# The first sample's normalising and transposing placed ahead of the masks, the folded columns and the weights' remainders

### What does this kernel compute?

```python
h = jnp.maximum(_layernorm(x, axis=-1), 0.0)
x = x + _L0_gnn_ref(h, adj, L0_gnn_W, L0_gnn_a)

def _L0_gnn_ref(inp, adj, W, a):
    h = jnp.matmul(inp, W)
    e_src = jnp.einsum('bnf,f->bn', h, a[:OUT_F, 0])
    e_dst = jnp.einsum('bnf,f->bn', h, a[OUT_F:, 0])
    e = jax.nn.leaky_relu(e_src[:, :, None] + e_dst[:, None, :], negative_slope=ALPHA)
    e = jnp.where(adj[None, :, :] == 0, NEG_INF, e)
    return jax.nn.relu(jnp.matmul(jax.nn.softmax(e, axis=-1), h))
```

### What was edited?

The masks and the folds of "first" no longer open VectorE's program; they become a function hung in front of the first sample's `norm_low`, so that its `stats` and `normalise` come ahead of them. On ScalarE the rounding of "up" moves from before the first `turn` to before the first `project`. On GpSimd the remainders of "first" move from before the first `rstd` to before the second one, with those of "up".

```diff
--- before.py
+++ after.py
@@ -433,7 +433,7 @@
             run(POOL, {"rstd": rstd_, "hid_low": hid_low_, "finish": finish, "finish_full": finish_full,
                        "down_low": down_low_, "beta": beta_,
                        "out": out},
-                {("rstd", 0): remainders("first"), ("rstd", 1): remainders("up"), ("hid_low", 0): remainders("full"),
+                {("rstd", 1): remainders("first", "up"), ("hid_low", 0): remainders("full"),
                  ("finish_full", 0): remainders("down", "gats"), ("rstd", 2): remainders("heads")})
 
         @block.scalar
@@ -570,19 +570,11 @@
                         "exps": exps, "turn_probs": turn_probs, "mix": mix, "mix_full": mix_full, "rows": rows_,
                         "down": down, "qk": qk, "scores": scores, "turn_heads": turn_heads, "spread_inv": spread_inv,
                         "turn_inv": turn_inv},
-                {("turn", 0): rounding("first", "up"), ("turn", 1): rounding("full"), ("rows", 0): rounding("down", "gats"),
+                {("turn", 0): rounding("first"), ("project", 0): rounding("up"), ("turn", 1): rounding("full"), ("rows", 0): rounding("down", "gats"),
                  ("mix_full", 0): rounding("heads")})
 
         @block.vector
         def _(dve):
-            dve.wait_ge(*all_of("first"))
-            by_tile = setup_adj.rearrange("p t (q u) -> p t u q", u=T)
-            for t in range(T):
-                for mask, test, value in ((mask_zero, ALU.is_equal, MASKED), (mask_neg, ALU.is_le, MASKED),
-                                          (mask_far, ALU.is_equal, -MASKED)):
-                    dve.tensor_scalar(mask[:, t, :].rearrange("p (u q) -> p u q", u=T), by_tile[:, t], 0.0, value,
-                                      test, ALU.mult).then_inc(s_masks, 1)
-
             folds = [0]
 
             def fold(junk, w, a, to):
@@ -619,8 +611,16 @@
                 dve.wait_ge(*all_of("gats"))
                 fold_gats(1, 2)
 
-            fold_gats(0)
-            assert folds[0] == FOLDS["first"]
+            def masks_and_folds():
+                dve.wait_ge(*all_of("first"))
+                by_tile = setup_adj.rearrange("p t (q u) -> p t u q", u=T)
+                for t in range(T):
+                    for mask, test, value in ((mask_zero, ALU.is_equal, MASKED), (mask_neg, ALU.is_le, MASKED),
+                                              (mask_far, ALU.is_equal, -MASKED)):
+                        dve.tensor_scalar(mask[:, t, :].rearrange("p (u q) -> p u q", u=T), by_tile[:, t], 0.0, value,
+                                          test, ALU.mult).then_inc(s_masks, 1)
+                fold_gats(0)
+                assert folds[0] == FOLDS["first"]
 
             def norm_low_(l, s, n, before):
 
@@ -805,7 +805,7 @@
                       "qk_low": qk_low, "hid_low": hid_low_, "down_low": down_low_, "rows_low": rows_low, "probs_low": probs_low_,
                       "values": values, "scores": scores, "head_inv": head_inv_, "mix_heads": mix_heads,
                       "out_project": out_project},
-                {("hid_low", 0): fold_full, ("finish_full", 0): fold_rest})
+                {("norm_low", 0): masks_and_folds, ("hid_low", 0): fold_full, ("finish_full", 0): fold_rest})
 
         @block.tensor
         def _(pe):
```

### What does the profiler show before the change?

The page is one execution under the profiler, slowest core; times in us unless marked ns, Lnnn a source line. Parts: engine busy times, 40 slices in busy tenths (PEclk is TensorE's granted clock), DMA queues, the critical chain, the costliest instruction groups (busy, mean ns, idle before and its releaser), DMA issues.

```text
span 2874.8 us, 58709 instructions
## 1 busy us (share of the span) xinstructions
PE 2711.0 (94%) x20992; PEld 2480.1 (86%) x20992; DVE 2512.7 (87%) x8054; ACT 2324.6 (81%) x6156; POOL 1032.9 (36%) x1298
## 2 busy tenths in 40 slices
PE   4899999999999999999999999999999999999996
PEld 3788888888888888888888888888888888888884
DVE  5789899899899899899899899899899899898884
ACT  3688888888888888888888888888888888888883
POOL 2333333333333333333333333333333333333332
PEclk7999999999999999999999999999999999999998
DMA  3000000000000000000000000000000000000000
GB/s 114 1 9 13 12 16 12 12 16 11 13 16 10 15 16 9 16 16 9 16 16 9 16 16 9 16 16 9 16 16 9 16 16 9 16 16 5 8 9 11
DMA packets 24594, 43.34 MB, mean 15 GB/s; under 512 B 3696, under 2 KB 6512, under 8 KB 24304
## 3 DMA queue, kind: packets, MB, share of 16 engines
q1 hardware_dynamic: 24304, 39.60, 4.2%
HBM read 22.81 MB, written 16.78 MB: 14 GB/s over the span
## 4 chain that ended last, share of the span: by engine, by line
PE 68%; DVE 28%; ACT 2%; issue 1%; POOL 1%; DMA 0%; POOLq 0%; SPq 0%; DVEq 0%
PE banks L830 13%; PE banks L824 12%; PE banks L825 12%; PE banks L817 12%; PE banks L842 10%; DVE probs L692 5%; PE banks L1059 4%; DVE hid_low L635 3%; DVE probs L777 3%; DVE probs L727 3%; DVE h_full_low L648 2%; PE banks L1040 2%; DVE h_buf L769 2%; PE banks L905 1%; DVE probs L748 1%; DVE y_out L692 1%
## 5 line engine op out<-in xcount | busy, mean ns | idle before, releaser
L842 PE MATMUL banks<-ident,probs 128*128 128x128 f32 x3072 | 461.9, 280 | 106.0 <-DVE probs L692 52.4
L842 PEld LDWEIGHTS banks<-ident,probs 128*128 128x128 f32 x3072 | 343.8, 141 | 161.5 <-DVE probs L736 64.4
L391 POOL TENSOR_TENSOR var_eps<-mean_var,eps 128x2 f32<-128x2 f32 x256 | 53.5, 209 | 935.8 <-DVE mean_var L680 935.8
L817 PE MATMUL banks<-h_buf,probs_t 128*128 128x256 f32 x1536 | 378.6, 383 | 0.7 <-ACT probs_t L502 0.7
L409 POOL TENSOR_TENSOR hid_low<-hid_t,hid_high 128x512 fp32r<-128x512 f32 x128 | 164.7, 1287 | 521.3 <-ACT hid_high L472 521.3
L817 PEld LDWEIGHTS banks<-h_buf,probs_t 128*128 128x128 f32 x1536 | 274.5, 192 | 29.4 <-ACT probs_t L502 1.1
L824 PE MATMUL banks<-w_full_high,hid_high 128*128 128x258 f32 (+1 forms) x1024 | 268.0, 294 | 10.1 <-DVE w_full_low L598 9.7
L496 ACT ACTIVATE probs<-probs,shift 128x256 f32<-128x256 f32 x512 | 257.7, 516 | 0.4 <-DVE probs L727 0.2
L825 PE MATMUL banks<-w_full_low,hid_high 128*128 128x258 f32 (+1 forms) x1024 | 257.0, 282 | 0.0
L551 ACT ACTIVATE probs<-probs,top 128x256 f32<-128x256 f32 x512 | 253.0, 497 | 3.9 <-DVE top L777 3.9
L777 DVE CUSTOM_DVE_ANT_0 probs<-banks,mask_far 128x256 f32<-128x256 f32 x512 | 185.8, 417 | 39.0 <-PE banks L1040 39.0
(11 more groups left out here) (170 smaller groups left out, 9546.1 us busy)
## 6 DMA issues: line engine op xcount, KB each, us to landing
out_dram<-y_out SPq DMA_DIRECT2D x64, 256.0 KB, 2.0
x_even<-in_x_dram SPq DMA_DIRECT2D x32, 256.0 KB, 2.7
x_odd<-in_x_dram SPq DMA_DIRECT2D x32, 256.0 KB, 2.7
probs_t<-in_L_gnn_mlp_w_dram SPq DMA_DIRECT2D x2, 512.0 KB, 7.4
probs<-in_L_gnn_W_fc_dram SPq DMA_DIRECT2D x1, 1024.0 KB, 8.9
y_out<-in_L_gnn_W_dram SPq DMA_DIRECT2D x2, 256.0 KB, 5.4
probs_t<-in_L_gnn_a_dram SPq DMA_DIRECT2D x2, 256.0 KB, 6.8
hid_t<-in_L_gnn_a_fc_dram SPq DMA_DIRECT2D x1, 512.0 KB, 9.5
```

The lines of the kernel that those rows point to most:

```text
L817: mm = pe.matmul(out, a, b, start=(k == 0), stop=(k == len(lhs) - 1))
L842: tr = pe.transpose(bank[:, b * 2 * P + a * P:b * 2 * P + (a + 1) * P], src[:, a, b * P:(b + 1) * P], ident[:, :])
```

### What were the times without the change?

| what | value |
|---|---|
| median of three runs | 2880.66 us |
| the profiled execution | 2876.54 us |
| its span in the trace | 2874.8 us |
| TensorE busy | 2711.0 us, 94% |
| VectorE busy | 2512.7 us, 87% |
| ScalarE busy | 2324.6 us, 81% |
| GpSimd busy | 1032.9 us, 36% |
| granted TensorE clock, 8 to 19 us | 1.00 |
| granted TensorE clock, 19 to 41 us | 0.69 |
| granted TensorE clock, 41 to 55 us | 0.70 |
| granted TensorE clock, 55 to 72 us | 0.75 |
| granted TensorE clock, 72 to 144 us | 0.93 |
| granted TensorE clock, 144 to 2000 us | 1.00 |

### What was expected?

VectorE was taken to bound the kernel in the first 19 us; 6.49 us leave its chain and 2.34 come back, so 2880.66 - 4.15 = 2876.5 us, range 2874.0 to 2879.3.

### What happened to the run time?

Change in run time: -0.15%.

The changed kernel takes 2874.97 us, the median of 22 runs (2874.35 to 2876.68). The kernel before, measured beside it in 22 runs, takes 2879.32 us (2876.46 to 2880.88). The ratio is 0.9985 with a 95% interval of 0.9979 to 0.9992: 4.35 us less. The profiled execution after took 2874.91 us with a span of 2873.0 us.

A forecast was written before the change was run, and what follows sets the result against it.

The forecast's parts named there:

- What leaves the path: VectorE before the first projection: statistics, normalising, transposes and their eviction, 12.31 to 18.80 us, leave the chain; 6.49 us.
- What comes back: GpSimd's remainders of the "up" weights, from about 10.9 us, hold up VectorE's folds; 2.34 us added.
- The sum: Start of the first projection: 7.96 + 4.35 + 2.34 = 14.65 us, 4.15 us earlier than 18.80.
- Carried to the end: Behind the first projection every engine keeps its order of work, so the 4.15 us shift reaches the end.
- The level: Time of the whole kernel: 2880.66 us before the change, less 4.15, gives 2876.5 us.
- x landing only with the weights: First x tile at the start: landing only with the weights, it would leave a gain of 1 to 2 us.
- A long stretch more at the clock's low level: TensorE's start-up: 25 to 45 us more at 0.7 cost 10 us, making 2886.5; slower by over 0.2%, chance 0.03.

### Why was the prediction right?

The main cause of the gain is that the first projection starts 4.15 us earlier, and that a pipeline of fixed order keeps what its first sample gains. The changed kernel's first projection starts at 14.65 us instead of 18.80, and the time fell by 4.35 us, from 2879.32 to 2874.97. With 16 and 32 folds added ahead of that projection it started 3.24 and 11.20 us later than in the kernel before, and the time rose by 3.50 and 10.27 us.

- **What leaves the path.** The prediction said that all 6.49 us between the end of the folds and the projection leave it, since the first x tile lands ahead of the weights. Of these, 6.16 left, as 0.33 us of waiting between the end of the folds and the projection remained. The reason held: x was there at 3.44 us, normalising was over at 6.25, and the masks began at 7.88 with the arrival of the weights as before (7.96).
- **What comes back.** It said that GpSimd's remainder of the "up" weights, 2.34 us, would now stand beside a fold and hold it, as it had held the normalising. The last fold took 2.51 us where its neighbour took 0.43. With that remainder put behind the folds alone, all folds took 0.42 us, the projection started at 12.95 us and the kernel took 2873.85 us, 5.47 less than before. The hold was foreseen to begin at 10.9 us and began at 11.37, which changed little, as any fold could be the one held: in another execution it was the third, with 2.55 us. The Trainium skill ("SBUF — State Buffer", Who interferes with whom) states that a VectorE instruction with two inputs in SBUF contends with a GpSimd instruction that reads SBUF, and that the later one waits for the whole of the other. The traces agree: 0.43 us alone, 2.51 beside 2.34 of GpSimd; and `norm_low` (VectorE's step for the low part of the turned rows), which has one of its two inputs in PSUM, took 0.68 us with GpSimd beside it for a part of that time, as it does without, and GpSimd took 2.41.
- **The sum.** Arrival of the weights, masks and folds, and the hold, 7.96 + 4.35 + 2.34, gave 14.65 us for the start, and the trace has 14.65. The agreement to the last digit is luck. The trace makes it 7.88 + 4.35 + 2.09 + 0.33: the weights landed 0.08 us earlier, the hold cost 2.09 us and not GpSimd's whole 2.34 (masks and folds took from 7.88 to 14.32 us), and the 0.33 us from the end of the folds to the first matmul, which the prediction put at nothing, made up for both. The same kernel in another execution started at 14.79.
- **A hold inside the 4.35 us.** Before the change and after it, the last mask took 1.27 us beside GpSimd's remainder of the "first" weights (1.35 and 1.36 us). With VectorE's order alone changed, the masks came when GpSimd had finished, all of them took 0.28 us, and masks and folds together 3.35 us (13.67 to 17.02). So 1.0 us of the serial chain is again a wait beside GpSimd; no run tried to take it out.
- **Carried to the end.** It said that the later order doesn't change and the shift stays. In the medians it does. In the single pair of traces it did not: 4.15 us had become 2.38 us by 118 us, 2.26 at 2000 us and 1.8 at the end. The prediction did not foresee that a single pair can be so far off. The kernel before had been profiled in an execution of 2876.54 us, 2.78 below its median, and the changed kernel in one at its median. A fixed price of an earlier start, with TensorE's clock taking 45 per cent of any move back, is not what the runs show: of the 11.20 us by which 32 more folds moved the start it would have left 6.2, and the time moved by 10.27 (7.2 to 14.7 by its interval). A price of a tenth of the move would not show in these runs. With VectorE's order alone changed, and GpSimd's and ScalarE's as before, the traces went the other way: 1.44 us at the start had become 3.3 us at 118 us (114.42 against 117.73), in the fastest of 11 runs of that kernel (2874.86 us, with a median of 2877.91).
- **The level.** The forecast of 2876.5 us counted from 2880.66, the median of three runs. Over 22 runs the kernel before takes 2879.32, 1.34 us less, and that is most of the 1.5 us between forecast and result. The change of 4.15 us was forecast and 4.35 measured.
- **The ways it could have failed.** x landing only with the weights: it landed at 3.44 us. A long stretch more at the clock's low level, 10 us: the clock's stretches did move, at 0.79 instead of 0.57 from 25 to 41 us and 0.63 instead of 0.70 from 41 to 55, and the traces drew together by under 2 us up to 2000 us.

Not every part of the change earned something. With ScalarE's rounding of "up" put back ahead of the first turning, the eviction of the turned rows moved from 8.41 to 10.89 us, still ahead of the end of the folds near 14.5, and the ratio stayed 0.9985. With VectorE's order alone changed the gain was 1.41 us: rstd, 0.9 us of work on GpSimd, then stood behind the remainder of the weights and kept VectorE idle for 6.55 us.

### What carries over to other kernels?

In this software pipeline with a fixed order per engine, the serial work ahead of the first sample's first matmul counted once and, as far as the runs resolve it, in full: what it shrank by is what the kernel gained, 4 us of 2879. Look for work that needs only what has already landed, put it in the time in which the engines wait for the rest, and move the helpers that it waits for too, here GpSimd's, or the wait moves there. Then look at which GpSimd instruction stands beside the VectorE chain: a single dependency that pushed it behind the folds brought the start forward by another 1.7 us, and the median by 0.7 to 1.1 us, which is less than these runs can resolve.

### What was not expected of the hardware?

A single execution measures a change of this size badly. The changed kernel ranged from 2874.35 to 2876.68 us in its first 22 runs and from 2872.75 to 2878.06 us in 11 others. One trace of the kernel with ScalarE's part put back and one of the changed kernel stood within 0.3 us of each other at 115 us and ended 2.3 us apart (spans 2875.3 and 2873.0 us). The last 82 us of them, first ScalarE's part put back, then the changed kernel:

```profile
2790.00:2872.00 82.00, 53.26 (x308) 41.75 (x308) 39.73 (x136) 34.39 (x95) 17.32 (x24) 0.82 0.02 7
```

```profile
2790.00:2872.00 82.00, 50.70 (x308) 40.57 (x308) 39.92 (x136) 34.44 (x96) 18.14 (x24) 0.85 0.03 10
```

308 matmuls took 53.26 us at a mean granted clock of 0.82 and 50.70 at 0.85. The difference arose after 2836 us: from 2790 up to there 200 matmuls took 32.81 and 32.82 us at 0.89 in both, and the 108 behind took 20.45 us at 0.74 and 17.88 at 0.79. As the pipeline runs empty TensorE pauses often, and how many of its matmuls meet the low level differs from one execution to the next. From 120 to 2790 us the clock is 1.00 in both kernels and the distance between their traces changes by under 0.3 us. The Trainium skill ("TensorE: Matmul & The Clock Gate", Part 1) states that the window of the activity monitor runs freely and isn't started by the kernel; these traces fit that and do not prove it.

The granted clock of the profile reads 1.00 ahead of the first change on record, and this is no measurement. At 15.00 and 15.22 us two matmuls of 258 columns start 0.22 us apart, which is the 1.2 GHz level (258 columns in 0.22 us are 1.2 in a nanosecond). At full speed, at 40 us of the kernel before, matmuls of 256 columns start 0.12 us apart. The values of 1.00 for the first 19 us in the table of the kernel before are to be read so, too: there the second and third matmul of the first projection start at 19.14 and 19.36 us, 0.22 apart. TensorE started at the low level in both kernels.
